# Where the gate's input is computed in the first attention, and the order of a sentence's first v projections in the second

## What was changed

In the first attention `gate_in` moves from ACT (p = 3, out of the normed rows xn) to DVE (at = 28 and 29, straight from X, with the factor 1/sqrt of the variance multiplied into r2 by one more small POOL operation). The statistics go from at = 15..19 to 12..16, the `normal` of the four row tiles from 24..27 to 37..39, POOL's `residual` (X + xn, for the store) from p = 3 to p = 4, ACT's `gate_high(.., 1)` and `ratio` to the second head of their steps and `ratio` behind the last copy of P, and `top_two` and `route` to other places. In the second attention, at the first half of a sentence's v (g even), tiles 0 and 1 are begun with the first half of x (kc = 0), ahead of the wait for the second half, and the tiles' banks become 7, 1, 0, 1 instead of 0, 1, 0, 1; `rank`, which uses bank 7 after that, waits for the copy of tile 0. The semaphore a_h is renamed h_in; hunks that only rename it, or hand `gate_in` on to the first experts' stage (where DVE does it too, at a = 4), are left out below.

```diff
@@ -781,16 +783,6 @@
                             e.wait_ge(q.m_y, 2 * (u // 8))
                         e.copy(OT[:, u % 8], bank[6][:]).then_inc(q.a_o, 1)
 
-                    def gate_in(bt):
-                        e.wait_ge(q.v_xl, 4 * bt + 4)
-                        e.wait_ge(q.p_r2, 5 * bt + 5)
-                        if bt:
-                            e.wait_ge(q.d_h, 16 * bt)
-                            e.wait_ge(q.m_h, 2 * bt)
-                        for t in range(TT):
-                            i = e.activation(hh[:, t], xn[:, t], ACT.Copy, scale=r2[:, t:t + 1])
-                        i.then_inc(q.a_h, 1)
-
                     def gate_high(bt, kc):
                         e.wait_ge(q.m_h, 2 * bt + kc + 1)
                         if kc == 0 and bt:
@@ -826,11 +818,11 @@
                             h = 2 * u + hl
                             copy_p(h, 0)
                             copy_p(h, 1)
-                            if p == 5 and hl == 0 and bt:
+                            copy_p(h, 2)
+                            if p == 5 and hl and bt:
                                 ratio(bt - 1)
-                            copy_p(h, 2)
-                            if p == 3 and hl == 0 and bt:
-                                gate_in(bt - 1)
+                            if p == 4 and hl and bt:
+                                gate_high(bt - 1, 1)
                             if h + 2 < 2 * NU:
                                 exps(h + 2)
                             if u + 2 + hl < NU:
@@ -839,10 +831,8 @@
                                 x_high(bt + 1, p - 1)
                             if p == 3 and bt and hl:
                                 gate_high(bt - 1, 0)
-                            if p == 4 and bt and hl == 0:
-                                gate_high(bt - 1, 1)
                         heads(u)
-                    return gate_in, gate_high, ratio
+                    return None, gate_high, ratio
 
 
...
 
+
+                    def gate_in(bt, half):
+                        if half == 0:
+                            e.wait_ge(q.p_r2, 5 * bt + 5)
+                            if bt:
+                                e.wait_ge(q.d_h, 16 * bt)
+                                e.wait_ge(q.m_h, 2 * bt)
+                        for t in (2 * half, 2 * half + 1):
+                            i = e.tensor_scalar(hh[:, t], X[:, bt % 3, t], mvs[:, 1, t, 0:1], r2[:, t:t + 1], ALU.subtract,
+                                                ALU.mult)
+                        if half:
+                            i.then_inc(q.h_in, 1)
+
                     def x_low(bt, kc):
                         e.wait_ge(q.a_xT, turned(bt, kc))
                         e.tensor_tensor(xTl[:, bt % 2, kc], x_bank(bt, kc)[:], xTh[:, bt % 2, kc].bitcast(F32),
@@ -952,26 +955,27 @@
                         bt, p = divmod(u, 8)
                         at = 10 * p + s
                         if bt:
-                            if at in (15, 16, 17, 18):
-                                stats(1, bt - 1, at - 15)
-                            elif at == 19:
+                            if at in (12, 13, 14, 15):
+                                stats(1, bt - 1, at - 12)
+                            elif at == 16:
                                 gather_stats(1, bt - 1)
-                            elif at in (24, 25, 26, 27):
-                                normal(1, bt - 1, at - 24)
-                            elif at == 48:
-                                top_two(e, q, 0, bt - 1, lg, v8, i8, if8, dv)
-                            elif at == 49:
-                                top_two(e, q, 1, bt - 1, lg, v8, i8, if8, dv)
-                            elif at == 50:
-                                top_two(e, q, 2, bt - 1, lg, v8, i8, if8, dv)
-                            elif at == 51:
+                            elif at in (28, 29):
+                                gate_in(bt - 1, at - 28)
+                            elif at in (37, 38):
+                                normal(1, bt - 1, at - 37)
+                            elif at == 39:
+                                normal(1, bt - 1, 2)
+                                normal(1, bt - 1, 3)
+                            elif at in (48, 49, 50):
+                                top_two(e, q, at - 48, bt - 1, lg, v8, i8, if8, dv)
+                            elif at == 55:
                                 top_two(e, q, 3, bt - 1, lg, v8, i8, if8, dv)
-                            elif at == 53:
-                                top_two(e, q, 4, bt - 1, lg, v8, i8, if8, dv)
-                            elif at == 54:
+                            elif at == 57:
                                 route(e, q, 0, bt - 1, 0)
                             elif at == 58:
                                 route(e, q, 0, bt - 1, 1)
+                            elif at == 59:
+                                top_two(e, q, 4, bt - 1, lg, v8, i8, if8, dv)
                             elif at in (60, 61, 62):
                                 route(e, q, 0, bt - 1, at - 58)
                         if bt == NB - 1:
...
-                            e.wait_ge(q.a_h, bt)
+                            e.wait_ge(q.h_in, bt)
                         e.wait_ge(q.p_r2, 5 * bt + 3)
-                        e.tensor_tensor(r2[:], ss[:], mhalf[:], ALU.pow).then_inc(q.p_r2, 2)
+                        e.tensor_tensor(r2[:], ss[:], mhalf[:], ALU.pow).then_inc(q.p_r2, 1)
+
+                        e.wait_ge(q.p_r2, 5 * bt + 4)
+                        e.tensor_tensor(r2[:], r2[:], rstds[:, 1], ALU.mult).then_inc(q.p_r2, 1)
 
                     def residual(bt):
-                        e.wait_ge(q.a_h, bt + 1)
+                        e.wait_ge(q.h_in, bt + 1)
+                        e.wait_ge(q.v_xl, 4 * bt + 4)
                         e.tensor_tensor(xn[:], X[:, bt % 3], xn[:], ALU.add).then_inc(q.p_xs, 1)
 
 
@@ -1144,7 +1152,7 @@
                                 gather(e, 0, q, a)
                         else:
                             scale(2 * u + 2)
-                        if p == 3 and bt:
+                        if p == 4 and bt:
                             residual(bt - 1)
                         if p == 1 and bt:
                             deviation(1, bt - 1)
...
@@ -1278,7 +1286,9 @@
 
 
                 def v_bank(g, t):
-                    return bank[t % 2] if g else bank[2 + t]
+                    if g == 0:
+                        return bank[2 + t]
+                    return bank[t % 2] if g % 2 else bank[(7, 1, 0, 1)[t]]
 
                 def experts_over(e):
                     for s, n in experts_finals:
@@ -1343,8 +1353,27 @@
                             i = e.matmul(o, xTl[:, kc, ts], h, start=False, stop=kc == 1)
                         i.then_inc(q.m_v, 1)
 
+
+                    def proj_v_first(g):
+                        for kc, t in ((0, 0), (0, 1), (1, 0), (1, 1), (0, 2), (1, 2), (0, 3), (1, 3)):
+                            if t == 0:
+                                e.wait_ge(q.v_xT, turned(g // 2, kc))
+                            elif kc == 0 and t < 3:
+                                e.wait_ge(v_rp, 2 * (4 * g - 1) + 3 - t)
+                            elif kc == 0:
+                                e.wait_ge(a_v, 4 * g + 2)
+                            h, l = Wh[:, kc, 2048:2560], Wl[:, kc, 2048:2560]
+                            o, ts = v_bank(g, t)[:], slice(t * 128, (t + 1) * 128)
+                            e.matmul(o, xTh[:, kc, ts], h, start=kc == 0, stop=False)
+                            e.matmul(o, xTh[:, kc, ts], l, start=False, stop=False)
+                            i = e.matmul(o, xTl[:, kc, ts], h, start=False, stop=kc == 1)
+                            if kc:
+                                i.then_inc(q.m_v, 1)
+
                     def proj(u):
-                        if u % 4 == 0:
+                        if u % 8 == 0:
+                            proj_v_first(u // 4)
+                        elif u % 4 == 0:
                             for t in range(TT):
                                 proj_v(u // 4, t)
                         proj_qk(u, 0)
...
@@ -1469,6 +1498,8 @@
                                 e.wait_ge(q.v_lg, bt)
                                 if bt == NB - 1:
                                     e.wait_ge(r_st, 9)
+                                else:
+                                    e.wait_ge(a_v, 8 * bt + 9)
                                 rank(e, 1, bt - 1)
                             if p == 3 and bt:
                                 gate_turn(bt - 1, 1)
```

More of the change, by code:

```diff
@@ L172, in __init__ @@
                 self.n_p = sem("n_p" + s)
-                self.a_h, self.a_hT, self.a_ev = (sem(n + s) for n in ("a_h", "a_hT", "a_ev"))
+                self.a_hT, self.a_ev = sem("a_hT" + s), sem("a_ev" + s)
+                self.h_in = sem("h_in" + s)
```

(11 more changed lines are left out.)

## The program it belongs to

```python
x = x + attn_a(layernorm(x), w_qkv, w_out, b_out)
x = x + ffn(layernorm(x), norm_w, gate_w, ...)
x = x + attn_b(layernorm(x), w_aq, w_ak, w_av, w_ao)
x = x + ffn(layernorm(x), norm_w, gate_w, ...)
# ffn's gate, for n = layernorm(x):
h = n * rsqrt(mean(n * n) + eps) * norm_w
logits = h @ gate_w.T + gate_b
vals, idx = top_k(logits, 2)
```

## The kernel as it stood

| | before |
|---|---|
| median of 3 runs | 2280.12 us (2278.27 to 2281.94) |
| profiled execution: its time | 2278.4 us |
| its span in the trace | 2276.6 us |
| PE busy | 2119.6 us (93%) |
| PEld busy | 1715.9 us (75%) |
| DVE busy | 1529.5 us (67%) |
| ACT busy | 1453.2 us (64%) |
| POOL busy | 1288.0 us (57%) |
| chain that ended last, by engine | PE 70%, DVE 10%, ACT 6%, POOL 6%, issue 4%, DMA 3% |

### One profiled run, no edit

How to read it: one execution, slowest core, us unless ns; L and a number is a source line. 1 busy time by engine, 2 the same in 40 slices (tenths; PEclk the granted TensorE clock), 3 DMA queues, 4 the chain that set the end, 5 groups by cost and what they waited for, 6 DMA issues and landing times.

```text
span 2276.6 us, 38393 instructions
## 1 busy us (share of the span) xinstructions
PE 2119.6 (93%) x11652; PEld 1715.9 (75%) x11652; DVE 1529.5 (67%) x4317; ACT 1453.2 (64%) x3769; POOL 1288.0 (57%) x1450
## 2 busy tenths in 40 slices
PE   7999999999999999898997999999999999899992
PEld 6677777777777776677886788888888888677882
DVE  7767676767777767465775667576675666656665
ACT  5868686868777777443443767677676676634443
POOL 4755555555555555466654546666666655556661
PEclk9999999999999999999998999999999999999996
DMA  3320000000000000523341001010010000523326
GB/s 129 130 84 29 1 29 1 29 1 29 1 29 1 20 1 22 168 92 83 111 139 63 19 27 39 10 38 29 29 38 10 20 19 13 209 68 94 142 88 243
DMA packets 55141, 132.34 MB, mean 58 GB/s; under 512 B 12257, under 2 KB 30209, under 8 KB 53921
## 3 DMA queue, kind: packets, MB, share of 16 engines
q1 hardware_dynamic: 37216, 92.58, 11.0%
q0 software_dynamic: 17728, 37.32, 6.0%
HBM read 81.51 MB, written 48.35 MB: 57 GB/s over the span
## 4 chain that ended last, share of the span: by engine, by line
PE 70%; DVE 10%; ACT 6%; POOL 6%; issue 4%; DMA 3%; SPq 0%; another core or an unknown queue 0%; ACTq 0%; POOLq 0%; DVEq 0%
PE bank L1402 5%; PE bank L619 5%; PE bank L1422 5%; PE bank L641 5%; PE bank L2110 4%; PE bank L601 3%; PE bank L1387 3%; PE bank L1321 2%; PE bank L2084 2%; PE bank L1323 2%; PE bank L2085 2%; PE bank L2086 2%; PE bank L1322 2%; ACT P L763 2%; PE bank L586 2%
## 5 line engine op out<-in xcount | busy, mean ns | idle before, releaser
L1107 POOL TENSOR_TENSOR P<-P,rc 128x128 f32<-128x128 f32 (+3 forms) x512 | 355.3, 725 | 352.9 <-DVE rc L926 352.6
L918 DVE CUSTOM_DVE_ANT_0 P<-bank,tab 128x512 f32<-128x512 f32 (+3 forms) x512 | 241.3, 486 | 132.8 <-PE bank L587 129.1
L763 ACT ACTIVATE P<-P,mn 128x128 f32<-128x128 f32 (+3 forms) x512 | 281.6, 552 | 39.3 <-DVE mn L918 36.1
L774 ACT COPY PT<-bank 128x512 f32<-128x512 f32 (+1 forms) x384 | 193.7, 515 | 103.1 <-PE bank L601 95.7
L1892 POOL TENSOR_TENSOR rf<-rp 128x512 f32<-128x512 f32 x128 | 163.4, 1277 | 137.4 <-DVE rp L1719 135.7
L1899 POOL TENSOR_TENSOR q<-rf,q 128x512 fp32r<-128x512 f32 x128 | 163.1, 1296 | 137.9 <-ACT q L1522 137.7
L601 PE MATMUL bank<-cst,P 128*128 128x128 f32 x1280 | 207.7, 277 | 28.9 <-ACT PT L774 15.9
L2314 POOL DMA_INDIRECT yD<-Yf,place x142 | 138.9, 978 | 138.7 <-ACT Yf L2174 127.3
L2160 ACT ACTIVATE sgf<-glf 128x256 f32<-128x256 f32 x142 | 59.3, 418 | 232.9 <-DVE glf L2231 232.9
L586 PE MATMUL bank<-q 128*128 128x512 f32 (+3 forms) x512 | 184.7, 372 | 14.2 <-DVE mn L918 9.9
L601 PEld LDWEIGHTS bank<-cst,P 128*128 128x128 f32 x1280 | 152.7, 141 | 59.1 <-ACT PT L774 21.2
(11 more groups left out here) (230 smaller groups left out, 5993.2 us busy)
## 6 DMA issues: line engine op xcount, KB each, us to landing
hD<-hh SPq DMA_DIRECT2D x16, 512.0 KB, 2.6
W1lf<-w1lD SPq DMA_DIRECT2D x2, 4096.0 KB, 13.0
yg<-yD SPq DMA_DIRECT2D x14, 512.0 KB, 4.5
X<-in_x SPq DMA_DIRECT2D x8, 512.0 KB, 4.5
stage<-in_w SPq DMA_DIRECT2D x8, 512.0 KB, 3.5
w1hD<-W1A SPq DMA_DIRECT2D x8, 512.0 KB, 2.6
w1lD<-stage SPq DMA_DIRECT2D x8, 512.0 KB, 3.6
rD<-xn SPq DMA_DIRECT2D x8, 512.0 KB, 2.9
```

The costliest lines, as they stand in the source:

```text
L763: i = e.activation(ps, ps, ACT.Exp, bias=mn[:, pb, t:t + 1], scale=-1.0, accum_out=rs[:, pb, t:t + 1])
L774: e.copy(PT[:, h % 2, PTO[cs[0]]:PTO[cs[0]] + w], bank[4 + n % 2][:, 0:w]).then_inc(q.a_pt, 1)
L918: e.tensor_tensor_reduce(out=P[:, pb, OFF[t]:OFF[t] + w], in0=score(h, t), in1=tab[:, 512 - w:512], scale=-SLOPES[h % 16], scalar=3e38, op ...
L1107: i = e.tensor_tensor(ps, ps, rc[:, h % 3, t:t + 1].broadcast_to([128, w]), ALU.mult)
```

## Forecast, written ahead of the run

PE was taken to bound both attentions, so only its gaps could be won. The terms -7 - 6 - 6 + 5 = -14 us gave 2266 us, 8 times in 10 between 2257 and 2276 us.

## Timing with the edit

Faster: a run takes 1.0% less time than it did.

The changed kernel takes 2255.11 us (median of 5 runs, 2254.8 to 2262.1) against 2279.45 us (2270.37 to 2281.94): ratio 0.9896, 95% interval 0.9876 to 0.9915, that is 24 us or 1.0% faster. The forecast was 2266 us in 2257 to 2276: the direction held, the time lies under the range. The execution that was profiled took 2262.1 us; in it PE waits once 6.7 us for a DMA at the start of the second experts, as the second line of the next fence shows. Such a wait, of 5.0 to 6.9 us, is in the traces of all six kernels of this document that change the first attention and in neither of the two that leave it as it was; why is not settled.

The account below looks back on a forecast made before the run.

Parts of the forecast that it names:

- PE bounds both attentions, and only its gaps can be won.: Both attentions: PE busy 105.07 of 110 us and 88.90 of 90; gaps about 5 and 1.1 us for a sentence.
- The wait for x's low part at p = 2 goes, 6 us.: First attention: `attend` waits six times, 8.2 us, for x that DVE makes after the four normals; 6 us off.
- ACT's relief and the maxima, together 6 us.: First attention: gate_in leaves ACT, gate_high moves; of 15.9 us waiting for copied P and 9.9 for maxima, 6 us off.
- DVE's added and moved work gives 5 us back, as later maxima.: First attention: four more DVE operations a sentence, normals at p = 3 and 4 delay maxima; some 5 us back.
- The second attention gives 7 us.: First v projection of seven sentences waits 1.1 us, 7.7 in all; six matmuls ahead cover it; 7 us off.
- The other side, 2286 us by delayed maxima,: DVE's 2 to 3 us in seven sentences precedes awaited maxima; about 20 us back, some 2286 us; slower: 0.05.

Follow-up runs that it names:

- the three experiments built on it: Against the kernel before: second attention's part alone, 2271.73 us; four normals later, 2274.13 us; normals later and statistics earlier, 2265.49 us.
- the three built on that: Against the changed kernel: second attention's code of before, 2264.97 us; gate_in back on ACT, 2258.83 us; second gate_high copy back, 2264.82 us (one run).

## Review

### Why the prediction was right in direction and too small

The change made the kernel 24 us faster (2279.45 to 2255.11 us, ratio 0.9896, 0.9876 to 0.9915); 14 us were forecast, with 2257 us as the lower bound. The main cause is where the gate's work stands in the first attention: four waits of PE in each sentence went or shrank (one for x's low part, two for P copied by ACT, one for P scaled by POOL), PE's idle time fell from 4.96 to 1.62 us in a sentence, a sentence from 115.5 to 112.0 us, and six such sentences are 21 us. With the first attention's part alone the first attention took 873.2 us instead of 894.3. The forecast's sum gave this half 7 us: it counted ACT's relief too small, had no term for POOL, and gave 5 us back that did not come back.

- *PE bounds both attentions, and only its gaps can be won.* Right. PE was busy 110.5 us of a sentence before and 110.4 after; the gain is idle time.
- *The wait for x's low part at p = 2 goes, 6 us.* Right in mechanism, a little small: with only the four normals moved behind x's low part the step lost 1.41 us, and in six sentences that is 8.5 us.
- *ACT's relief and the maxima, together 6 us.* Mis-sized. Put back on ACT (and there without the subtraction of the mean), the gate's input made the step p = 3 1.06 us longer, 6.4 us in six sentences; the second copy of the gate's transposed input, put back in front of the copies of P, made the step p = 4 0.49 us longer, 2.9 us. That is 9.3 us from ACT alone. The waits for copied P had been read (15.9 us) and then less than half of them was counted.
- *A term that the sum did not have: POOL.* PE's wait for scaled P, 12.1 us in all and 0.6 us in each sentence, was not in the forecast at all. POOL stood 3.82 us waiting for the statistics and then did 3.4 us of small operations ahead of the scaling of P. With the statistics three places earlier, on top of the moved normals, the step p = 2 went from 12.56 to 11.76 us and the step p = 1 from 13.14 to 13.37: 0.57 us less in a sentence, 3.4 us in six.
- *DVE's added and moved work gives 5 us back, as later maxima.* This is the step that failed most plainly. DVE did get busier (83.56 to 83.91 us in a sentence), and a new wait did come, 0.8 us in each of six sentences, 4.8 us; but it stands at the routing's `rank` at p = 5, where the wait for maxima of 0.8 us stood before, and the step p = 5 is 13.44 us against 13.41. Nothing was given back on balance.
- Added up: 8.5 + 6.4 + 2.9 + 3.4 = 21.2 us, which is the 21 us measured; the forecast had 6 + 6 - 5 = 7. The 14 us between them are 2.5 of x's low part, 3.3 of ACT, 3.4 of POOL and the 5 that were not given back.
- *The second attention gives 7 us.* Too large. The wait of 1.1 us for x's second half went, but 0.44 us of it came back in front of the last tile and of q's projection, whose banks ACT had still to empty. With this part alone the step took 14.97 us instead of 15.65 and the kernel 5 us less (ratio 0.9979, 0.9961 to 0.9997). The forecast saw that the bank for the first tile was free; it did not ask what would wait next in the same chain, ACT's copies of v, once the first wait was gone.
- *The other side, 2286 us by delayed maxima,* did not come about. Nor do its terms give that time: with 20 us in place of the 5 the sum comes to 2281 us.

21.2 and 4.8 us make 26 us, against 24 measured (19 to 28 by the interval); by time the two parts alone were worth 14 us (9 to 19) and 5 us (1 to 9). The two profiled executions are only 16.3 us apart. In them the first attention, from 50.5 to 944.8 us of the span before, is 18.9 us shorter and not 21, as the first and the last sentence took 2.2 us more; one step of the second attention is 4.9 us longer by a stall (last section); at the start of its last `attend` the changed kernel is 23.1 us ahead, and it loses 6.8 us behind that, where PE waits 6.7 us for a DMA at the start of the second experts. Whether the stall and this wait are in the other executions too, and whether they belong to the change, is not shown.

### What to carry to other kernels

Where an engine is busy 96% of a repetition and repetitions agree to a tenth of a microsecond, list its waits inside one of them and count each that the change takes the cause from: four waits of 0.6 to 1.4 us in a sentence were worth 21 us here, with DVE, ACT (twice) and POOL behind them. An instruction that waits in a queue worked off in order can cost what stands behind it: POOL's wait for statistics was PE's wait for scaled P. When a wait is taken away, look for the next one in the same chain before the whole of it is counted.

### What the runs showed of the hardware that was not expected

A DVE operation between two SBUF tiles (one of the four normals) took 0.78 us while POOL was scaling P in SBUF, and three of them together took 1.06 us while POOL was idle; so the place of the four normals mattered by more than their own length. In one sentence of the kernel before, the three normals that began while a POOL operation was under way each ended 0.15 us after that operation (at 304.87, 305.92 and 306.65 us, POOL's at 304.72, 305.77 and 306.50). The Trainium skill, "SBUF — State Buffer", section "Who interferes with whom", says that tensor_scalar in its two-port mode and GpSimd share a port pair and that the later of the two is held off until the other ends. The lengths and ends in this trace agree with it; which mode these operations ran in no run shows.

In every trace one step of the second attention is longer than its like: p = 2 of the third sentence. Where it is longest, DVE stands still ahead of a rotary product at the end of its p = 1. In the changed kernel:

```profile
1430.26 0.17 DVE L1765 RECIPROCAL rc<-rs 128x4 f32<-128x4 f32 x1
1435.44 0.69 DVE L1748 TENSOR_TENSOR rp<-bank,tab 128x512 f32<-128x512 f32 x1 [5.02 <-remote]
```

The profile finds no semaphore of the kernel that ends these 5.02 us. A single instruction packet of 16,384 bytes is under way in them, from 1432.3 us for 2.4 us; the DMA view of 1431 to 1436 us has it as

```profile
q8 instruction: 1, 0.02, 3.0%
```

PE then waits 3.9 us for the row maxima that DVE makes behind the product, and after that its granted clock is 0.50, the lower of its two levels (1.2 and 2.4 GHz), for 3.4 us (the windows' columns as in the section on the result):

```profile
PE bank L1398 <- DVE mn L1757: 3.9, 1, 3.9
```

```profile
1432.13:1441.43 9.30, 5.40 (x32) 4.20 (x30) 5.34 (x11) 3.41 (x8) 2.54 (x2) 1.00 0.16 58
1441.43:1444.84 3.41, 3.41 (x11) 2.64 (x9) 1.23 (x5) 3.18 (x10) 2.21 (x2) 0.50 0.00 0
```

The step took 8.35 us in the sentences around it, 9.24 us here in the kernel before, 9.8, 10.4 and 11.8 us in the three experiments built on it, and 13.7, 14.1, 15.0 and 15.4 us in the changed kernel and the three built on that. In the kernel before and the three built on it PE waited 0.6 to 3.2 us in this step and its granted clock stayed at 1.00; in the other four it waited 3.5 to 4.3 us and its clock was 0.50 for 3.4 or 6.8 us after that. So the step costs more than its wait: of the 5.75 us above 8.35 in the changed kernel 3.9 are the wait, and the rest is the time at the lower clock. Against the kernel before, 4.4 to 6.2 us of the first attention's gain are missing again in these four.

The Trainium skill, "Runtime: NRT & Kernel Launch", section "Instruction fetch mechanics", has instructions arrive in blocks of 16 KiB through the sequencer's own DMA queue and calls the cost of a new block mostly hidden. The packet's size agrees. That the packet is the cause is not shown: it is in all eight traces, 2.2 to 2.8 us long, while DVE stood 0.5 us ahead of this product in the kernel before and 1.8 to 5.5 us in the seven others (in one of them, 2.3 us, the profile puts it to PE), and in three of these it went on 0.2 to 1.9 us before the packet's end. Why DVE stood longer in the four is open too: no run took it apart.
